# An expert stage in blocks of 256 and 128 rows, and six score banks in one attention period

## Chip, core and metric

One core of a Trainium2 chip runs the whole program in one launch. The metric is device time in microseconds (us) of that core, the median of several runs. The engines are TensorE (PE in the rows; its weight loads are PEld), VectorE (DVE), ScalarE (ACT), GpSimd (POOL) and SyncE (SP, which issues most of the DMAs).

## The reference, cut to what matters

Two layers over 2 x 2048 rows of 256: attention plus a mixture of experts, then a state-space layer plus a linear layer. The change touches the first layer only:

```python
qkv = x @ c_attn_w + c_attn_b                    # 16 heads of 16
weights = softmax(where(causal, q @ k.T * scale, -inf))
attn = weights @ v

logits = xn @ gate_w_moe + gate_b_moe            # 8 experts
tw, ti = top_k(logits, 2)
h = gelu(einsum('bsd,edf->besf', xn, w1) + b1)   # 256 -> 1024
eo = einsum('besf,efd->besd', h, w2) + b2        # 1024 -> 256
moe = einsum('besd,bse->bsd', eo, wdense)
```

## The kernel before

The program runs in five stages, each closed by a barrier of all five engines (`stage_end`). Every engine's order is written out by hand; semaphores carry what one engine needs from another.

**Stage 1** ends with the routing (L1467 to L1521). VectorE ranks the 8 logits of each of the 4096 rows, counts rows per expert with eight scans (`run`), and gives each expert whole blocks of BR = 256 rows (TB = 2 tiles of 128). `ex` holds the blocks per expert, their running sum and the first row; `place` becomes the row at which each (row, expert) pair lands, `slot`; `eid` is the table that names the expert of every block. `dv.link` issues an operation and waits for its result, `dv.mark` only issues it.

With 2 x 4096 pairs and 8 experts, NBLK = 39 blocks of 256 always suffice. All 39 are computed, whatever the counts; unfilled rows are zeros, written into `xs_d` at the head of stage 2.

**Stage 2** is the attention in NG = 8 periods of four heads each. PSUM has eight banks. TensorE, in `attention`, follows a plan made by `period_plan`: `score` units (one head, 128 keys against up to 512 queries), `pv` units (the value matmuls of the four heads of the step before, into bank 7), and units of a ring in banks 0 to 3: row maxima of the *next* period (`max`, `turn`), and `back`, four transposes that bring a finished group of 512 queries to VectorE. A period has 160 scores, in 40 steps of four. Scores use banks 4, 5 and 6 in turn (SRING = 3), so score n waits until ScalarE's exponential n - 3 (`exps`, L1108) has been taken out. On the diagonal GpSimd masks a triangle (`triangles`) before the value matmuls may start; there the scores have 512, 384, 256 and 128 columns. The last period (LAST_PLAN) has no next period, so its ring holds only the four `back` units, while banks 0 to 3 are kept for them as before. While the periods run, GpSimd scatters the normalized rows into `xs_d` by `slot`.

**Stage 3** is the expert stage. For each block TensorE transposes the two tiles (`rows_in`), ScalarE scales them into `xgT` (`columns`), TensorE multiplies by w1 in eight column groups (`hidden`, three PSUM banks in turn), ScalarE applies GELU (`gelu`), and TensorE multiplies by w2 for each tile (`down`); VectorE adds the bias (`result`). The transposes of the next block stand between the two `down` groups. SyncE loads the weights of block i + 2 (2052 KB, three buffers) when the results of block i - 1 are out, and stores each block's rows in `ys_d`.

**Stage 4** gathers each row's two expert rows and joins them; **stage 5** is the second layer.

The wait of a score and the loop of the expert stage:

```python
back = n - SRING if n >= SRING else max(k for k in range(NE) if k % SRING == n) - NE
pe.wait_ge(s_exp, g * NE + (back + 1 + NE))
o = ps[:, 4 + n % SRING, q0:CH]
...
for t in range(TB):
    down(i, t)
    if i + 1 < NBLK and t == 0:
        for k in range(KD):
            rows_in(i + 1, k)
```

Of the kernel before, what the change touches and what calls it, by code (L numbers as in the profile page):

```python
# [63 lines left out]
NBLK = (TOPK * T + E * (BR - 1)) // BR  # L64
WRING = 3
EW = KD * DF + KF * D + KF
# [66 lines left out]
SRING, PRING = 3, 8  # L133
LATE, SPARE = 2, 8
# [75 lines left out]
def build(nc, x, aw, ab, pw, pb, ln_g, ln_b, abel_w, abel_b, gate_w, gate_b, experts, b2, gens, gens_t,  # L210
          mix_w, mix_b, in_wt, conv_w, conv_b, xp_wt, dt_wt, dt_b, a_log, dd, out_wt, tern_wt, alpha, tern_b, out):
    with ExitStack() as ctx:
# [32 lines left out]
        xs_d = dram("expert_in", [NBLK * BR, D])  # L245
        ys_d = dram("expert_out", [NBLK * BR, YW])
# [22 lines left out]
        eid = sb("eid", [P, NBLK], at=m0)  # L269
# [51 lines left out]
        blk = sb("blk", [P, NBLK], at=m1)  # L321
        blki = sb("blki", [P, NBLK], I32, at=m1)
        ex = sb("ex", [P, 6, E], at=m1)
# [156 lines left out]
        def _(sp):  # L480
# [96 lines left out]
            def load_block(i, par):  # L577
                sp.dma_start(xg[:, par, :, :], rows(xs_d)[:, i * TB:(i + 1) * TB, :]).then_inc(s_xg[par], 16)
# [39 lines left out]
            for c in range(NBLK):  # L618
                sp.dma_start(rows(xs_d)[:, c * TB:(c + 1) * TB, :], zero[:, :, :].broadcast_to([P, TB, D])).then_inc(s_zd, 16)
# [22 lines left out]
            def store_block(i, par):  # L642
                sp.wait_ge(s_yb, TB * (i + 1))
                sp.dma_start(rows(ys_d)[:, i * TB:(i + 1) * TB, :], yb[:, par, :, :]).then_inc(s_ys[par], 16)

            for i in range(NBLK):
                if i + 2 < NBLK:
                    sp.wait_ge(s_tp, KD * (i + 1))
                    load_block(i + 2, i % 2)
                if i and i + 2 < NBLK:  # L650
                    sp.wait_ge(s_yr, TB * i)
                    load_experts(i + 2)
                if i:
                    store_block(i - 1, (i - 1) % 2)
# [99 lines left out]
        def _(pool):  # L754
# [25 lines left out]
            po.link(pool.iota(blki[:, :], pattern=[[1, NBLK]], base=0, channel_multiplier=0))  # L780
# [192 lines left out]
        def _(act):  # L973
# [129 lines left out]
            def exps(g, base, plan):  # L1103
                for n, (h, qc, kt, q0) in enumerate(EU):
                    if n % HG == 0:
                        act.wait_ge(s_pv, g * STEPS + (n // HG + 1))
                    act.wait_ge(s_score, g * NE + (n + 1))
                    act.activation(Pt[:, n % PRING, q0:CH], ps[:, 4 + n % SRING, q0:CH], ACT.Exp, scale=SCALE).then_inc(s_exp, 1)  # L1108
# [10 lines left out]
            def columns(i, k):  # L1119

                act.wait_ge(s_tp, 2 * i + k + 1)
                act.activation(xgT[:, k, :], ps[:, 5 + k, 0:BR], ACT.Identity,  # L1122
                               bias=lng[:, 1, k:k + 1], scale=lng[:, 0, k:k + 1]).then_inc(s_xgT, 1)
# [254 lines left out]
        def _(dve):  # L1378
# [121 lines left out]
            dv.link(dve.tensor_scalar(exi[:, 0, :], run[:, :, NT - 1], float(BR - 1), None, ALU.add))  # L1500
            dv.link(dve.tensor_single_scalar(exi[:, 1, :], exi[:, 0, :], BR.bit_length() - 1, ALU.logical_shift_right))
            dv.link(dve.tensor_copy(ex[:, 0, :], exi[:, 1, :]))
            dv.link(dve.tensor_tensor_scan(ex[:, 1, :], onet[:, 0:E], ex[:, 0, :], 0.0, ALU.mult, ALU.add))
            dv.link(dve.tensor_tensor(ex[:, 2, :], ex[:, 1, :], ex[:, 0, :], ALU.subtract))
            dv.link(dve.tensor_scalar(ex[:, 3, :], ex[:, 2, :], float(BR), None, ALU.mult))
            dv.link(dve.tensor_tensor(place, before, run[:, :, :].rearrange("p e t -> p t e"), ALU.add))
            dv.link(dve.tensor_tensor(place, place, total, ALU.subtract))
            dv.link(dve.tensor_tensor(place, place, ex[:, 3:4, :].broadcast_to([P, NT, E]), ALU.add))
            for k, sk in enumerate((s0, s1)):
# [5 lines left out]
            dv.mark(dve.tensor_copy(blk[:, :], blki[:, :]))  # L1515
            dv.link(dve.memset(eid[:, :], 0.0))
            for e in range(E):
                dv.link(dve.scalar_tensor_tensor(out=eid[:, :], in0=blk[:, :], scalar=ex[:, 1, e:e + 1], in1=eid[:, :],
                                                 op0=ALU.is_ge, op1=ALU.add))
            dv.link(dve.tensor_scalar(eid[:, :], eid[:, :], float(E - 1), None, ALU.min))  # L1520
            dv.link(dve.tensor_copy(eidi[:, :], eid[:, :]))  # L1521
# [61 lines left out]
            def result(i, t):  # L1583

                par, n = i % 2, TB * i + t
# [4 lines left out]
                dve.tensor_tensor(y, ps[:, 3 + t, 0:D], b2b[:, i % WRING, :], ALU.add).then_inc(s_yr, 1)  # L1590
# [5 lines left out]
            for i in range(NBLK):  # L1596
                for t in range(TB):
# [162 lines left out]
        def _(pe):  # L1760
# [148 lines left out]
            def attention(g, gm, base, plan, par, loads, between=()):  # L1909

                r, done = 0, 0
                for step, u in enumerate(plan):
# [4 lines left out]
                    if u[0] == "score":  # L1917
# [27 lines left out]
                    if base + r >= MRING:  # L1945
# [32 lines left out]
            def rows_in(i, k):  # L1978
# [4 lines left out]
                for t in range(TB):  # L1983
# [3 lines left out]
            def hidden(i, f):  # L1987
# [5 lines left out]
                if n > 2:  # L1993
                    pe.wait_ge(s_gelu, n - 2)
                for k in range(KD):
                    last = mm(ps[:, n % 3, 0:BR], w1[:, i % WRING, k, f * P:(f + 1) * P], xgT[:, k, :], k == 0, k == KD - 1)
                last.then_inc(s_hid, 1)

            def down(i, t):

                if i:
                    pe.wait_ge(s_yr, TB * (i - 1) + t + 1)
                for f in range(KF):
                    if t == 0:
                        pe.wait_ge(s_gelu, i * KF + f + 1)
                    last = mm(ps[:, 3 + t, 0:D], hT[:, f, t * P:(t + 1) * P], w2[:, i % WRING, f, :], f == 0, f == KF - 1)
# [4 lines left out]
            for i in range(NBLK):  # L2011
                for f in range(KF):
                    hidden(i, f)
                for t in range(TB):
# [244 lines left out]
```

## Time and profile before

| | us |
|---|---|
| median of 3 runs | 2938.51 (2934.3 to 2939.07) |
| the profiled execution: time | 2936.24 |
| the profiled execution: span | 2934.5 |
| last attention period, about | 1100 to 1193 |
| expert stage | 1198 to 1757 |
| stage 4, about | 1757 to 1900 |
| stage 5 | from 1900 |

The span runs from the first instruction to the last; all times of rows count from its start. A row of the instructions in order of time begins with its start and with the time from the first start to the last end of the instructions that it joins (x and their number). Matmuls overlap, so the pace is read from starts, not from durations. Each fp32 matmul is recorded twice, each time with a weight load. In brackets stands how long the engine was idle before, and what it waited for.

### The profile page before, as it was taken

The numbers are of one execution on the slowest core, as the hardware profiler recorded it, in microseconds if no ns is written. First come the engines' busy times: TensorE is split into PE (matmuls) and PEld (weight loads), VectorE is DVE, ScalarE is ACT, GpSimd is POOL, SyncE is SP. The second block draws the span as 40 slices with busy tenths as digits, with TensorE's granted clock in tenths as the row PEclk, the third lists the DMA queues.
The fourth block names the chain that finished last, engine by engine and source line by source line (L and its number), as shares of the span: only waits on it lengthen the run. The fifth ranks groups of instructions, "written<-read, shape, count | busy, mean of one in ns | idle before, by whom it ended". The sixth has DMA issues, their size and how long they took to land.

```text
span 2934.5 us, 39118 instructions
## 1 busy us (share of the span) xinstructions
PE 2582.6 (88%) x12534; PEld 1297.8 (44%) x12534; DVE 2057.8 (70%) x4263; ACT 1665.9 (57%) x3091; POOL 1216.8 (41%) x1354
## 2 busy tenths in 40 slices
PE   6889899999999998899999996867888888888865
PEld 4555433333333332688888885722222222222212
DVE  7689688889889880111111115728999999999997
ACT  4631466666666668433333333347867767768662
POOL 4330122222222222000000008528988879889885
PEclk9999999999999999999999997978789788798777
DMA  6676323323323301255555537526666666666663
GB/s 213 199 170 188 109 41 61 61 42 62 60 41 64 58 20 37 87 195 201 197 194 191 189 121 228 167 70 157 173 153 173 154 168 175 151 176 169 151 169 93
DMA packets 219944, 390.96 MB, mean 133 GB/s; under 512 B 56777, under 2 KB 156748, under 8 KB 214748
## 3 DMA queue, kind: packets, MB, share of 16 engines
q1 hardware_dynamic: 213596, 371.66, 47.1%
q0 software_dynamic: 6144, 16.82, 1.8%
q8 instruction: 100, 1.64, 0.2%
q14 instruction: 104, 0.85, 0.1%
HBM read 304.61 MB, written 83.79 MB: 132 GB/s over the span
## 4 chain that ended last, share of the span: by engine, by line
PE 49%; DVE 23%; issue 8%; ACT 7%; POOL 5%; DMA 3%; SPq 0%; POOLq 0%; ACTq 0%; DVEq 0%
PE ps L1762 47%; DVE hh L1735 9%; DVE mp L1540 5%; DVE ps L1722 3%; POOL Ch L954 3%; DMA dA<-step_rows 2%; ACT Pt L1108 1%; DVE ps L1537 1%; ACT dA L1304 1%; POOL yg L863 1%; PE ps L1960 1%; PE ps L1984 1%; DMA yg<-expert_out,slot 0%; DVE zs L1744 0%; DVE x1e L1657 0%
## 5 line engine op out<-in xcount | busy, mean ns | idle before, releaser
L1108 ACT ACTIVATE Pt<-ps 128x512 f32<-128x512 f32 (+3 forms) x1280 | 593.4, 539 | 246.7 <-PE ps L1762 244.8
L1540 DVE TENSOR_REDUCE mp<-ps 128x1 f32<-128x512 f32 (+3 forms) x1152 | 642.2, 596 | 35.8 <-PE ps L1762 29.8
L954 POOL TENSOR_TENSOR Ch<-hh,Cb 128x1024 f32<-128x1024 f32 x256 | 604.5, 2363 | 46.4 <-DVE hh L1735 46.4
L1762 PE MATMUL ps<-qk 99*128 99x512 bf16 (+7 forms) x2560 | 582.7, 353 | 37.8 <-ACT Pt L1108 17.1
L1735 DVE TENSOR_TENSOR_SCAN hh<-dA,hst,ps 128x512 f32<-128x512 f32 x384 | 471.4, 1265 | 0.0
L830 POOL TENSOR_SCALAR_AFFINE_SELECT Pt<-Pt 128x128 f32<-128x128 f32 x512 | 145.8, 293 | 723.7 <-ACT Pt L1108 713.1
L1762 PEld LDWEIGHTS ps<-qk 96*128 96x128 bf16 (+1 forms) x2560 | 214.0, 98 | 500.6 <-DVE mp L1540 213.4
L1304 ACT ACTIVATE dA<-dA,A 128x512 f32<-128x512 f32 x512 | 338.0, 713 | 151.1 <-DMA dA<-step_rows 148.5
L1722 DVE TENSOR_TENSOR ps<-ps,Bb 128x512 f32<-128x512 f32 x512 | 326.5, 684 | 60.7 <-PE ps L1762 59.4
L1590 DVE TENSOR_TENSOR yb<-ps,b2b 128x256 f32<-128x256 f32 x78 | 33.2, 425 | 459.0 <-PE ps L1762 459.0
L1762 PE MATMUL ps<-Pt,vg 128*32 128x512 f32 (+3 forms) x2560 | 303.1, 546 | 2.8 <-POOL Pt L830 2.8
L863 POOL DMA_INDIRECT yg<-expert_out,slot x64 | 61.5, 962 | 587.7 <-SPq L468 569.2
L1127 ACT ACTIVATE hT<-ps,we 128x256 f32<-128x256 f32 x312 | 148.0, 474 | 241.6 <-PE ps L1762 241.6
L1762 PE MATMUL ps<-we,hT 128*128 128x256 f32 x1248 | 282.0, 379 | 0.0
L1762 PE MATMUL ps<-xgT,we 128*128 128x256 f32 x1248 | 277.6, 381 | 0.8 <-ACT xgT L1122 0.8
L1762 PEld LDWEIGHTS ps<-xgT,we 128*128 128x128 f32 x1248 | 238.3, 191 | 33.9 <-issue 1.2
L1762 PEld LDWEIGHTS ps<-we,hT 128*128 128x128 f32 x1248 | 234.2, 190 | 30.3
L1762 PE MATMUL ps<-Ch,fold 128*32 128x512 f32 x1024 | 170.8, 746 | 59.7 <-DVE hh L1735 56.9
L1762 PE MATMUL ps<-dtx,pick 32*128 32x512 f32 x1024 | 183.0, 760 | 39.5 <-DVE hh L1735 39.4
L1537 DVE CUSTOM_DVE_ANT_0 ps<-ps,mask_q 128x128 f32<-128x128 f32 x512 | 148.1, 294 | 28.0 <-PE ps L1762 24.8
L1762 PE MATMUL ps<-xin,inw 128*128 128x512 f32 x256 | 135.1, 657 | 35.1 <-ACT zs L1282 19.4
L1735 DVE TENSOR_TENSOR_SCAN hh<-dA,ps 128x512 f32<-128x512 f32 x128 | 149.3, 1203 | 4.7 <-ACT dA L1304 4.7
(289 smaller groups left out, 2984.0 us busy)
## 6 DMA issues: line engine op xcount, KB each, us to landing
dA<-step_rows SPq DMA_DIRECT2D x256, 512.0 KB, 4.7
we<-in_experts SPq DMA_DIRECT2D x39, 2052.0 KB, 7.8
qk<-qk_parts SPq DMA_DIRECT2D x192, 128.0 KB, 5.2
qk_parts<-q SPq DMA_DIRECT2D x32, 384.0 KB, 3.0
expert_out<-yb SPq DMA_DIRECT2D x39, 257.0 KB, 8.9
expert_in<-zero SPq DMA_DIRECT2D x39, 256.0 KB, 4.9
xg<-expert_in SPq DMA_DIRECT2D x39, 256.0 KB, 2.7
step_rows<-dt SPq DMA_DIRECT2D x128, 64.0 KB, 3.5
```

Of the source, the lines that this page charges most:

```text
L830: pool.affine_select(out=t, in_=t, compare_op=ALU.is_ge, fill=0.0, base=0, pattern=[[1, P]], channel_multiplier=-1).then_inc(s_tri, 1)
L863: pool.indirect_dma_start(yg[:, c % DEEP, t, k, :], None, ys_d[:, :], bass.IndirectOffsetOnAxis(ap=slot[:, i, k:k + 1], axis=0)).then_inc( ...
L954: pool.tensor_tensor(Ch[:, k % 6, :, :], hh[:, k % HRING, :, :], Cb[:, par:par + 1, :].broadcast_to([P, 2, CH]), ALU.mult).then_inc(s_Ch, 1)
L1108: act.activation(Pt[:, n % PRING, q0:CH], ps[:, 4 + n % SRING, q0:CH], ACT.Exp, scale=SCALE).then_inc(s_exp, 1)
L1127: act.activation(hT[:, f, :], ps[:, (i * KF + f) % 3, 0:BR], ACT.Gelu, bias=b1[:, i % WRING, f:f + 1]).then_inc(s_gelu, 1)
L1304: ins = act.activation(dA[:, k % ARING, a, :], dA[:, k % ARING, a, :], ACT.Exp, scale=A[:, d, g:g + 1])
L1537: ins = dve.tensor_tensor_reduce(out=own, in0=own, in1=mask_q[:, :], scale=1.0, scalar=MASKED, op0=ALU.add, op1=ALU.max, accum_out=mp[:, q ...
L1540: ins = dve.tensor_reduce(part, slot[:, 0:plain], AX.X, ALU.max)
L1590: dve.tensor_tensor(y, ps[:, 3 + t, 0:D], b2b[:, i % WRING, :], ALU.add).then_inc(s_yr, 1)
L1722: dve.tensor_tensor(b, b, Bb[:, par, :], ALU.mult).then_inc(s_Bu, 1)
L1735: ins = dve.tensor_tensor_scan(hh[:, k % HRING, a, :], dA[:, k % ARING, a, :], ps[:, 2 * (k % XRING) + a, :], start, ALU.mult, ALU.add)
L1762: return pe.matmul(o, lhsT, rhs, start=start, stop=stop, **kw)
```

## The change

The first PAIRS = 32 blocks keep 256 rows; ONES = 7 more have one tile of 128 rows each, so the number of blocks stays 39 and the number of tiles falls from 78 to 71. An expert gets whole pairs first, and a last tile of 128 where its count of tiles is odd; if the pairs need more than 32 blocks or fewer, the table moves pairs into the other kind. A short block computes 128 columns in `hidden`, one `down` group, and its next block's transposes stand ahead of that group. In the last attention period the scores use six banks (4, 5, 6, 0, 1, 2) and the four `back` units all use bank 3.

```diff
-NBLK = (TOPK * T + E * (BR - 1)) // BR
+PAIRS = TOPK * T // BR
+ONES = E - 1
+NBLK = PAIRS + ONES
+TILES = PAIRS * TB + ONES
+def tiles_of(i):
+    return TB if i < PAIRS else 1
+def first_tile(i):
+    return TB * min(i, PAIRS) + max(0, i - PAIRS)
...
+LAST_BANKS, LAST_BACK = (4, 5, 6, 0, 1, 2), 3
+def score_bank(n, plan):
+    return LAST_BANKS[n % len(LAST_BANKS)] if plan is LAST_PLAN else 4 + n % SRING
...
-                sp.dma_start(xg[:, par, :, :], rows(xs_d)[:, i * TB:(i + 1) * TB, :]).then_inc(s_xg[par], 16)
+                sp.dma_start(xg[:, par, 0:tiles_of(i), :], rows(xs_d)[:, first_tile(i):first_tile(i + 1), :]).then_inc(s_xg[par], 16)
...
-                sp.wait_ge(s_yb, TB * (i + 1))
-                sp.dma_start(rows(ys_d)[:, i * TB:(i + 1) * TB, :], yb[:, par, :, :]).then_inc(s_ys[par], 16)
+                sp.wait_ge(s_yb, first_tile(i + 1))
+                sp.dma_start(rows(ys_d)[:, first_tile(i):first_tile(i + 1), :], yb[:, par, 0:tiles_of(i), :]).then_inc(s_ys[par], 16)
...
-                    sp.wait_ge(s_yr, TB * i)
+                    sp.wait_ge(s_yr, first_tile(i))
                     load_experts(i + 2)
...
-                act.activation(hT[:, f, :], ps[:, (i * KF + f) % 3, 0:BR], ACT.Gelu, bias=b1[:, i % WRING, f:f + 1]).then_inc(s_gelu, 1)
+                n = tiles_of(i) * P
+                act.activation(hT[:, f, 0:n], ps[:, (i * KF + f) % 3, 0:n], ACT.Gelu, bias=b1[:, i % WRING, f:f + 1]).then_inc(s_gelu, 1)
...
             def ring(gm, gx, base, plan):
 
                 for r, u in enumerate(ring_of(plan)):
-                    slot = ps[:, r % MRING, :]
+                    slot = ps[:, r % MRING if plan is not LAST_PLAN else LAST_BACK, :]
...
-                        back = n - SRING if n >= SRING else max(k for k in range(NE) if k % SRING == n) - NE
-                        pe.wait_ge(s_exp, g * NE + (back + 1 + NE))
-                        o = ps[:, 4 + n % SRING, q0:CH]
+                        ring = len(LAST_BANKS) if plan is LAST_PLAN else SRING
+                        if SRING <= n < ring:
+                            pe.wait_ge(s_free, base)
+                        else:
+                            back = n - ring if n >= ring else max(k for k in range(NE) if k % SRING == n) - NE
+                            pe.wait_ge(s_exp, g * NE + (back + 1 + NE))
+                        o = ps[:, score_bank(n, plan), q0:CH]
...
+                    if plan is LAST_PLAN:
+                        bank = LAST_BACK
+                        pe.wait_ge(s_free, base + r)
+                    elif base + r >= MRING:
                         pe.wait_ge(s_free, base + (r - MRING + 1))
...
+                cols_in = tiles_of(i) * P
                 for k in range(KD):
-                    last = mm(ps[:, n % 3, 0:BR], w1[:, i % WRING, k, f * P:(f + 1) * P], xgT[:, k, :], k == 0, k == KD - 1)
+                    last = mm(ps[:, n % 3, 0:cols_in], w1[:, i % WRING, k, f * P:(f + 1) * P], xgT[:, k, 0:cols_in], k == 0, k == KD - 1)
...
-                for t in range(TB):
-                    down(i, t)
-                    if i + 1 < NBLK and t == 0:
+                for t in range(tiles_of(i)):
+                    if i + 1 < NBLK and t == tiles_of(i) - 1:
                         for k in range(KD):
                             rows_in(i + 1, k)
+                    down(i, t)
```

TensorE's queue in the expert stage, one block before (`idf,xg` are transposes, `we,hT` the w2 matmuls, `xgT,we` the w1 matmuls):

```order
L1762 MATMUL ps<-we,hT 128x256 x8
L1984 MATMUL ps<-idf,xg 128x128 x4
L1762 MATMUL ps<-we,hT 128x256 x8
L1762 MATMUL ps<-xgT,we 128x256 x16
L1762 MATMUL ps<-we,hT 128x256 x8
```

and after, from the last pair block into the first short ones:

```order
L1816 MATMUL ps<-xgT,we 128x256 x16
L1816 MATMUL ps<-we,hT 128x256 x8
L2045 MATMUL ps<-idf,xg 128x128 x2
L1816 MATMUL ps<-we,hT 128x256 x8
L1816 MATMUL ps<-xgT,we 128x128 x16
L2045 MATMUL ps<-idf,xg 128x128 x2
L1816 MATMUL ps<-we,hT 128x256 x8
```

A short block has half the w1 columns, one w2 group in place of two, and two transposes, which now precede that group.

VectorE's queue in the routing, before, from the scans (`run`) to `place` (here `top`):

```order
L1498 SCALAR_TENSOR_TENSOR run<-onet,ps 128x32 x8
L1500 TENSOR_SCALAR exi<-run 128x8
L1501 TENSOR_SCALAR exi<-exi 128x8
L1502 CAST ex<-exi 128x8
L1503 SCALAR_TENSOR_TENSOR ex<-onet,ex 128x8
L1504 TENSOR_TENSOR ex<-ex 128x8
L1505 TENSOR_SCALAR ex<-ex 128x8
L1506 TENSOR_TENSOR top<-ps,run 128x256
L1507 TENSOR_TENSOR top<-top,ps 128x256
L1508 TENSOR_TENSOR top<-top,ex 128x256
```

and after, the last seven of the 19 short operations and what follows them:

```order
L1540 SCALAR_TENSOR_TENSOR ex<-over,ex 128x8
L1542 TENSOR_SCALAR ex<-ex 128x8
L1543 SCALAR_TENSOR_TENSOR ex<-ex,over 128x8
L1545 TENSOR_TENSOR ex<-ex 128x8
L1546 TENSOR_TENSOR ex<-ex 128x8
L1547 TENSOR_TENSOR ex<-ex 128x8
L1548 TENSOR_TENSOR top<-ps,run 128x256
L1549 TENSOR_TENSOR top<-top,ps 128x256
L1550 TENSOR_TENSOR top<-top,ex 128x256
L1551 TENSOR_TENSOR top<-top,ex 128x256
L1552 TENSOR_TENSOR top<-top,ex 128x256
L1553 TENSOR_TENSOR top<-top 128x256
```

Six short operations have become 19 (12 by `link`, seven by `mark`), and three more operations over 256 elements stand behind them. Further on, the table `eid` is built by ten operations (two over 320 and 376 elements) in place of an eight-fold chained pass with four operations around it.

TensorE's queue at the start of the last attention period, before, with the semaphores that it waits for:

```order
L1960 MATMUL ps<-idf,oT 128x128 [waits s_oT,s_free]
L1960 MATMUL ps<-idf,oT 128x128 x3
L1762 MATMUL ps<-qk 128x512 [waits s_exp,s_mrow0]
L1762 MATMUL ps<-qk 128x512 [waits s_exp] x3
L1762 MATMUL ps<-qk 128x384 [waits s_exp] x4
L1762 MATMUL ps<-Pt,vg 32x512 [waits s_oT,s_vg,s_tri]
```

and after:

```order
L2021 MATMUL ps<-idf,oT 128x128 [waits s_oT,s_free]
L2021 MATMUL ps<-idf,oT 128x128 x3
L1816 MATMUL ps<-qk 128x512 [waits s_exp,s_mrow0]
L1816 MATMUL ps<-qk 128x512 [waits s_exp] x2
L1816 MATMUL ps<-qk 128x512 [waits s_free]
L1816 MATMUL ps<-qk 128x384 [waits s_free] x2
L1816 MATMUL ps<-qk 128x384 [waits s_exp] x2
L1816 MATMUL ps<-Pt,vg 32x512 [waits s_oT,s_vg,s_tri]
```

Scores 3, 4 and 5 now wait for VectorE (`s_free`: all ring units of the periods before taken out); from score 6 on the exponential waited for is six back, not three. The order of the matmuls themselves is unchanged.

## Rows read from the trace of the kernel before

**Rows 1.** The head of the page: span and instructions.
```profile
span 2934.5 us, 39118 instructions
```

**Rows 2.** Busy time by window: length, PE, PEld, DVE, ACT, POOL; clock, DMA share, GB/s.
```profile
1100.00:1197.00 97.00, 80.76 (x497) 20.71 (x495) 3.41 (x10) 74.43 (x164) 25.78 (x73) 0.96 0.10 29
1198.00:1757.00 559.00, 558.07 (x2651) 490.92 (x2652) 97.79 (x231) 189.07 (x391) 0.00 (x0) 0.99 0.54 180
```

**Rows 3.** Instructions in order of time: start, extent, engine, line, operation; one expert block.
```profile
1301.66 7.07 PE L1762 MATMUL ps<-xgT,we 128*128 128x256 f32 x32
...
1303.01 0.35 SPq L627 DMA_DIRECT2D we<-in_experts  x1
...
1304.45 0.47 ACT L1127 ACTIVATE hT<-ps,we 128x256 f32<-128x256 f32 x1 [0.39 <-PE ps L1762]
...
1308.57 3.62 PE L1762 MATMUL ps<-we,hT 128*128 128x256 f32 x16
...
1312.02 0.60 PE L1984 MATMUL ps<-idf,xg 128*128 128x128 f32 x4
...
1312.46 3.62 PE L1762 MATMUL ps<-we,hT 128*128 128x256 f32 x16
```

**Rows 4.** Instructions in order of time: steps late in the last attention period.
```profile
1182.13 2.06 ACT L1108 ACTIVATE Pt<-ps 128x512 f32<-128x512 f32 x4 [0.39 <-PE ps L1762]
...
1182.79 0.39 PE L1762 MATMUL ps<-qk 99*128 99x512 bf16 x1 [0.32 <-ACT Pt L1108]
...
1183.11 1.06 PE L1762 MATMUL ps<-Pt,vg 128*32 128x512 f32 x8
...
1184.11 0.82 PE L1762 MATMUL ps<-qk 99*128 99x512 bf16 x3
1184.59 2.06 ACT L1108 ACTIVATE Pt<-ps 128x512 f32<-128x512 f32 x4 [0.39 <-PE ps L1762]
...
1186.99 1.64 ACT L1108 ACTIVATE Pt<-ps 128x384 f32<-128x384 f32 x4 [0.34 <-PE ps L1762]
```

**Rows 5.** Who waited for whom, 1108 to 1198 us: total, times, longest.
```profile
ACT Pt L1108 <- PE ps L1762: 16.2, 34, 1.3
```

**Rows 6.** The chain that ended last, in order of time: start, length; the routing.
```profile
192.19 1.01 DVE run L1498 x8
...
193.22 0.18 DVE exi L1500
...
194.46 0.61 DVE top L1506
...
195.55 0.44 DVE top L1508
...
198.70 0.18 DVE blk L1515
...
201.76 0.03 DVEq L468
```

**Rows 7.** Matmuls of 128 fp32 columns in order of time; costliest groups: weight loads.
```profile
328.96 0.49 PE L1762 MATMUL ps<-gt,ones_s 128*128 128x128 f32 x2 [2.72 <-DVE gt L1575]
328.96 0.71 PE L1762 MATMUL ps<-gt,ones_s 128*128 128x128 f32 x4 [2.72 <-DVE gt L1575]
328.96 0.52 PEld L1762 LDWEIGHTS ps<-gt,ones_s 128*128 128x128 f32 x4 [3.12 <-DVE gt L1575]
L1762 PEld LDWEIGHTS ps<-xgT,we 128*128 128x128 f32 x1248 | 238.3, 191 | 33.9 <-issue 1.2
```

**Rows 8.** DMA issues, 1303 to 1317.25 (KB, us to landing); busy time by window.
```profile
we<-in_experts SPq DMA_DIRECT2D x1, 2052.0 KB, 7.9
1303.50:1310.50 7.00, 7.00 (x34) 6.16 (x33) 0.00 (x0) 3.32 (x7) 0.00 (x0) 1.00 0.93 308
```

**Rows 9.** Instructions in order of time: the start of the last attention period.
```profile
1100.49 0.42 DVE L1566 TENSOR_TENSOR ao<-ps,rec 128x256 f32<-128x256 f32 x1
...
1101.06 2.35 PE L1762 MATMUL ps<-qk 99*128 99x512 bf16 x5 [0.32 <-ACT Pt L1108]
```

More of the change, by code:

```diff
@@ L1499, in _ @@
             dv.settle()
[L1500 to L1504, printed above, removed]
@@ L1505, in _ @@
-            dv.link(dve.tensor_scalar(ex[:, 3, :], ex[:, 2, :], float(BR), None, ALU.mult))
+            pairs, count, pairs_to, pair_row, single, single_to, number, single_row, split, spill = (ex[:, i, :] for i in range(10))
+            dv.link(dve.tensor_scalar(exi[:, 0, :], run[:, :, NT - 1], float(P - 1), None, ALU.add))
+            dv.link(dve.tensor_single_scalar(exi[:, 1, :], exi[:, 0, :], P.bit_length() - 1, ALU.logical_shift_right))
+            dv.link(dve.tensor_single_scalar(exi[:, 0, :], exi[:, 1, :], 1, ALU.logical_shift_right))
@@ new lines, in _ @@
+            dv.link(dve.tensor_copy(ex[:, 0:2, :], exi[:, :, :]))
+            dv.mark(dve.tensor_tensor_scan(pairs_to, onet[:, 0:E], pairs, 0.0, ALU.mult, ALU.add))
+            dv.mark(dve.scalar_tensor_tensor(out=single, in0=pairs, scalar=-2.0, in1=count, op0=ALU.mult, op1=ALU.add))
+            dv.link(dve.tensor_scalar(split, pairs, float(BR), None, ALU.mult))
+            dv.mark(dve.tensor_tensor_scan(single_to, onet[:, 0:E], single, 0.0, ALU.mult, ALU.add))
+            dv.mark(dve.tensor_scalar(over[:, 0:1], pairs_to[:, E - 1:E], -float(PAIRS), 0.0, ALU.add, ALU.max))
@@ new lines, in _ @@
+            dv.mark(dve.tensor_scalar(over[:, 1:2], pairs_to[:, E - 1:E], float(BR), -float(TILES * P), ALU.mult, ALU.add))
+            dv.link(dve.tensor_tensor(pair_row, pairs_to, pairs, ALU.subtract))
+            dv.mark(dve.tensor_scalar(pair_row, pair_row, float(BR), None, ALU.mult))
+            dv.link(dve.tensor_tensor(number, single_to, single, ALU.subtract))
+            dv.link(dve.scalar_tensor_tensor(out=number, in0=over[:, 0:1].broadcast_to([P, E]), scalar=float(TB), in1=number,
+                                             op0=ALU.mult, op1=ALU.add))
@@ new lines, in _ @@
+            dv.mark(dve.tensor_scalar(single_row, number, float(P), float(PAIRS * BR), ALU.mult, ALU.add))
+            dv.link(dve.scalar_tensor_tensor(out=spill, in0=number, scalar=float(ONES), in1=over[:, 1:2].broadcast_to([P, E]),
+                                             op0=ALU.is_ge, op1=ALU.mult))
+            dv.link(dve.tensor_tensor(single_row, single_row, spill, ALU.add))
+            dv.link(dve.tensor_tensor(single_row, single_row, split, ALU.subtract))
+            dv.link(dve.tensor_tensor(single_row, single_row, pair_row, ALU.subtract))
@@ L1513, in _ @@
                 dv.link(dve.tensor_copy(wt[:, k, :], sm[:, 4 + k, :]))
[L1515 to L1521, printed above, removed]
+            past = top[:, 0:2, :, :].rearrange("p k t e -> p (k t) e")[:, 0:NBLK + 1 + ONES, :]
+            by_pair, by_single = slice(0, NBLK + 1), slice(NBLK + 1, NBLK + 1 + ONES)
+            dv.link(dve.tensor_copy(blk[:, :, :], blki[:, :, :]))
+            dv.mark(dve.tensor_tensor(past[:, by_pair, :], blk[:, by_pair, :].broadcast_to([P, NBLK + 1, E]),
+                                      ex[:, 2:3, :].broadcast_to([P, NBLK + 1, E]), ALU.is_ge))
+            dv.link(dve.scalar_tensor_tensor(out=blk[:, by_single, 0], in0=over[:, 0:1].broadcast_to([P, ONES]), scalar=-float(TB),
+                                             in1=blk[:, by_single, 0], op0=ALU.mult, op1=ALU.add))
+            dv.link(dve.tensor_tensor(past[:, by_single, :], blk[:, by_single, :].broadcast_to([P, ONES, E]),
+                                      ex[:, 5:6, :].broadcast_to([P, ONES, E]), ALU.is_ge))
+            dv.link(dve.tensor_reduce(eid[:, :], past, AX.X, ALU.add))
+            own, other = eid[:, PAIRS:NBLK], eid[:, by_single]
+            dv.link(dve.tensor_tensor(own, own, other, ALU.subtract))
+            dv.link(dve.scalar_tensor_tensor(out=own, in0=blk[:, by_single, 0], scalar=0.0, in1=own, op0=ALU.is_lt, op1=ALU.mult))
+            dv.link(dve.tensor_tensor(own, own, other, ALU.add))
+            dv.link(dve.tensor_scalar(eid[:, 0:NBLK], eid[:, 0:NBLK], float(E - 1), None, ALU.min))
+            dv.link(dve.tensor_copy(eidi[:, :], eid[:, 0:NBLK]))
             stage_end(dve, 1)
@@ L1982, in rows_in @@
                     pe.wait_ge(s_xgT, KD * i)
-                for t in range(TB):
+                for t in range(tiles_of(i)):
                     last = pe.transpose(ps[:, 5 + k, t * P:(t + 1) * P], xg[:, i % 2, t, k * P:(k + 1) * P], idf[:, :])
```

41 lines of the change are left out of this document (24 added, 17 removed).

## Prediction

> **What bounds the kernel now.** I read the page's head first, then the table of stages by window, then inside two stages the instructions in order of time. The profiled execution spans 2934.5 us [rows 1]. The change touches three places, each with a limit of its own, so the global shares say little.
>
> Expert stage, 1198 to 1757 us: TensorE is busy for 558.07 of 559.00 us at a granted clock of 0.99 (full level, 2.4 GHz, save its first microseconds) [rows 2]. Nothing else counts there: what TensorE sheds, the stage sheds. One block, from 1301.66 on: 32 records of w1 until 1308.57 (6.91), 16 records of w2 until 1312.02 (3.45), four transposes until 1312.46 (0.44), 16 records of w2 again (3.45): 14.25 us [rows 3]. Each fp32 matmul shows as two records; a record of 256 columns takes 6.91 / 32 = 0.216 us, at 2.4 GHz two cycles a column.
>
> Last attention period, about 1100 to 1193 us: neither engine is full, TensorE 80.76 of 97, ScalarE 74.43 [rows 2]. ScalarE's four exponentials of a step start at 1182.13, the next four at 1184.59: a step of 2.46 us, of which ScalarE works 2.06 and sits idle 0.39 for TensorE [rows 4]. All its waits of this kind between 1108 and 1198 us come to 16.2 us in 34 places [rows 5]. The cause is in the rows: with three banks, score 4 of a step (1182.79) waits for the first exponential; then TensorE goes into the value matmuls (1183.11) and brings the next scores only from 1184.11, when ScalarE has run dry.
>
> Routing, 192 to 202 us: VectorE's short operations stand one behind the other on the chain until the barrier at 201.8 [rows 6]. What is added there is paid in full.
>
> **The change part by part.**
>
> *Expert blocks.* 39 blocks stay, but the last seven hold one tile. Each sheds 16 of its 32 w2 records: 3.45 us. It sheds two of four transposes: 0.22 us. Its w1 records keep their number and go from 256 to 128 columns; this shape (128x128 fp32 weights, 128 fp32 columns) runs once before: four records, 0.71 us in all, 0.49 us for the first two, so (0.71 - 0.49) / 2 = 0.11 us each, with one weight load per record [rows 7]. So 32 x 0.11 = 3.5 us in place of 6.91. A short block: 3.55 + 0.22 + 3.45 = 7.22 us; saved 14.25 - 7.22 = 7.03, times seven: **49.2 us**. The pair blocks run in the old order, so they cost what they did.
>
> What must stay hidden: GELU. Four w1 records now take 0.44 us for one GELU; at 256 columns it takes 0.47 [rows 3], and half the columns should make it shorter, but if it stayed at 0.47 it would be the pace: 8 x 0.03 = 0.2 us a block, under 2 us in all. The three banks of w1 results stay. The transposes for the next block now stand ahead of the only w2 group, so ScalarE makes xgT ready while that group's 3.45 us run.
>
> Weights: 2052 KB for each block, whatever its size, issued 1.35 us into a block (1303.01) for the block after next, landing after 7.9 us, so 9.3 us into the block [rows 3, 8]. Two short blocks last 14.4 us: covered by 5 us, less what the small bias row behind them takes. But the 16 DMA engines are 0.93 busy while the weights run [rows 8], that is about 0.93 x 7 = 6.5 us of a 7.22 us block for the weights, and inputs, outputs and bias come on top. So the queue is near its limit, for five loads only (34 to 38); I allow 0 to 4 us for it and take 0, since the margin of a whole block is consumed only little by little. Stores and input loads are half as long and have a block of slack.
>
> *Six banks.* Score n waits for exponential n - 6 in place of n - 3, so all four scores of a step can stand ready before the value matmuls start; ScalarE has some 2 us of work while these take 1.0. Then the step is the larger of two: ScalarE alone needs 2.06 us from its first start to its last end, less what the next one's start overlaps; TensorE alone, three score gaps of 0.215 (0.82 for three, the last of 0.39), the handover from the last score to the value matmuls 0.32 (1182.79 to 1183.11), these and the way back 1.00 (1183.11 to 1184.11): 1.97 us [rows 4]. I take 1.97 us, 0.48 less (0.40 if the 2.06 hold). 18 of the 40 steps have the pitch of 2.46, the one shown is the last of them: 8.7 us. On the diagonal the first step is 2.40 us long (1184.59 to 1186.99) [rows 4], the others shorter, and there the value matmuls wait for GpSimd's masks, which six banks don't move: I take 0.45 for the first and 0.7 for the others together, 1.15 for each of three diagonals, and 0.4 for the two steps around each eviction, where ScalarE also carries 0.6 us of eviction: 4.6 us. Sum **13.3 us**. Bounds: 16.2 above (every wait of [rows 5]); below, 5, if the handover costs more than read and the diagonals give nothing. For the first diagonal of the period I count nothing.
>
> The new wait on the DVE ring stands ahead of score 3 of the period. Behind it, on TensorE, is the whole period. VectorE finishes the last unit of the period before at 1100.91 (0.42 from 1100.49), and score 3 went out at 1101.06 before [rows 9]: nothing lost. The outputs' ring of one bank is used four times in 90 us. What is late after this period: GpSimd's last mask and the barrier, which follow the last exponential as before and move up with it.
>
> *Routing.* Between run and place, 19 short operations replace six (0.207 us each when chained: 193.22 to 194.46 is 1.24). 12 are chained: 2.5 us; seven unchained go at the pitch of the scans, 1.01 / 8 = 0.13: 0.9. So 3.4 against 1.24: +2.2. Three more operations over 256 elements at 0.45: +1.35. The block table shrinks from eight chained passes (198.70 to 201.76 is 3.06) to ten operations, two of them over 320 and 376 elements (0.5 and 0.57 by the row of 256 elements): 2.8, so -0.25 [rows 6]. Sum **+3.3 us** (2.5 to 4.5). GpSimd's two extra iotas lie in the program's head, far ahead of their reader. The zero fill and the first load are shorter by seven tiles, off the chain.
>
> **Sum.** The profiled execution took 2936.24 us: -49.2 - 13.3 + 3.3 gives 2877.0, so **2877 us**. It lies 2.3 us under the median of the runs shown and inside their spread; I leave that in the range.
>
> **Rivals.**
>
> *The weight load becomes the bound of the short w1 records.* A load takes 0.19 us by its own row [rows 7], more than the 0.11 us of a record. If loads did not overlap, w1 would last 32 x 0.19 = 6.1 us and a block 9.75; saved 31.5 us: 2895. For it: half the columns hide half as much. Against: in the row of four, loads of 0.19 follow one another at (0.52 - 0.19) / 3 = 0.11 us, so they overlap. The Trainium skill ("TensorE: Matmul & The Clock Gate", section "Back-to-back issue gap") says that in a stream of load and matmul pairs both set the pace, about 81 ns at 128 columns; with two passes in a record, an estimate by that page is 0.16 us a record, a block of 8.9 us and 2889 us in all. The trace's 0.11 us speaks against it, on four records only. Chance 0.10 for 2885 to 2895.
>
> *The last period keeps its pace*, since TensorE was 0.83 busy anyway and a handover may hide there: 2890 if nothing is gained. Chance 0.10.
>
> *Slower than before: the short blocks starve for weights.* Each load is issued when its buffer comes free, two blocks ahead. If a load took L us from the start of a block, five short blocks would wait; the stage loses what it gained (with the period's gain and the routing, 59 us) only from (59 / 5) + 14.4 = 26 us a load, against 9.3 read above: at L = 28 it would be 2946 us. Chance 0.02.
>
> *It doesn't do what it says*: excluded by the order of the instructions, where seven short blocks and the new waits on the ring stand.
>
> **How the numbers follow.** Forecast 0.76, for 2868 to 2884: it takes in what routing (1 us either way), banks (+8 / -3), weights (+4) and the spread of the runs (2 either way) leave open, not all at their ends at once. Rivals 0.10, 0.10, 0.02; 0.02 for the unforeseen at no change. Range 2867 to 2891. A measurement of this kernel can tell about 0.2%, 6 us, from no change; every case but the last two lies beyond: faster 0.96, same 0.02, slower 0.02.
>
> **What would show it.** Right: 32 blocks at 14.25 us and seven at 7.2 with TensorE still full and at full clock; ScalarE's waits on TensorE in the last period down from 16.2 us to some 4; steps of 1.97; the barrier after routing at 205.1 in place of 201.8. Wrong: gaps between w1 records over 0.11, TensorE idle ahead of a short block (weights), steps near 2.4 or a value matmul waiting longer for the masks.

## The result, and the profile after

| | before, us | after, us |
|---|---|---|
| median | 2938.06 (2933.91 to 2939.64, 8 runs) | 2874.15 (2869.03 to 2881.82, 8 runs) |
| profiled execution: time / span | 2936.24 / 2934.5 | 2875.0 / 2873.3 |

The ratio after to before is 0.9785, with a 95% interval of 0.9773 to 0.9797: faster by 63.9 us. The prediction was 2877, so it lies 2.8 us too high and the time is inside both ranges given. Its three terms are each off by an amount of their own, and one claim of it failed: that the first diagonal of the last period gives nothing.

Both profiled spans, cut at the same events (first scan of the routing, barrier behind it, first and last exponential, first transposes of the expert stage, first gather of stage 4), give this account:

| stretch | before | after | difference | predicted |
|---|---|---|---|---|
| up to the first scan | 192.19 | 194.46 | +2.27 | - |
| scans to the barrier (routing) | 9.77 | 12.37 | +2.60 | +3.3 |
| from there to the first exponential | 128.90 | 127.46 | -1.44 | - |
| seven periods | 769.55 | 769.42 | -0.13 | - |
| last period | 91.70 | 76.51 | -15.19 | -13.3 |
| last exponential to the expert stage | 5.98 | 6.08 | +0.10 | - |
| expert stage | 563.86 | 515.28 | -48.58 | -49.2 |
| stages 4 and 5 | 1172.55 | 1171.69 | -0.86 | - |

The stretches that the change is not aimed at come to -0.06 us together; one by one they differ by up to 2.3 us, so that they cancel is luck. The +2.27 at the head is put down to chance: the ten profiles of the experiments below, with old and new routing code alike, have their first scan between 192.54 and 193.86.

**Expert stage.** Instructions in order of time, from the last w2 group of the last pair (start, extent, engine, line, operation), after:

```profile
1643.18 3.62 PE L1816 MATMUL ps<-we,hT 128*128 128x256 f32 x16
...
1646.63 3.73 PE L1816 MATMUL ps<-xgT,we 128*128 128x128 f32 x32
...
1647.28 3.50 ACT L1153 ACTIVATE hT<-ps,we 128x128 f32<-128x128 f32 x8 [3.20 <-PE ps L1816]
...
1650.21 0.38 PE L2045 MATMUL ps<-idf,xg 128*128 128x128 f32 x2
...
1650.42 3.62 PE L1816 MATMUL ps<-we,hT 128*128 128x256 f32 x16
...
1653.88 3.73 PE L1816 MATMUL ps<-xgT,we 128*128 128x128 f32 x32
```

They answer to [rows 3]. By starts, 32 w1 records take 1650.21 - 1646.63 = 3.58 us, 0.112 each (0.11 predicted from four); the two transposes 0.21; the 16 w2 records 3.46. One short block is 1653.88 - 1646.63 = 7.25 us, against 7.22 predicted. From GELU to GELU, 30 blocks of the pairs are 14.25 us apart (the first is 15.76 from the second, partly at the lower clock) and the short blocks 7.24 to 7.25. Busy time of the engines over the stage and over the short blocks, against [rows 2] and [rows 8] (length, PE, PEld, DVE, ACT, POOL; clock, DMA share, GB/s):

```profile
1186.00:1701.00 515.00, 510.16 (x2526) 452.14 (x2526) 90.21 (x213) 180.62 (x391) 0.00 (x0) 0.99 0.57 192
1646.60:1693.50 46.90, 46.90 (x332) 44.42 (x332) 8.89 (x21) 24.08 (x67) 0.00 (x0) 1.00 0.79 273
```

In the short blocks TensorE is busy for all of 46.90 us: no wait for weights, for GELU or for xgT. (In the first window the missing 5 us lie in the stage's first and last microseconds.)

**Last period.** Instructions in order of time in full steps, after, against [rows 4]:

```profile
1162.63 6.49 ACT L1132 ACTIVATE Pt<-ps 128x512 f32<-128x512 f32 x13
1163.61 0.55 PEld L1816 LDWEIGHTS ps<-qk 99*128 99x128 bf16 x4 [0.84 <-ACT Pt L1132]
1163.62 1.03 PE L1816 MATMUL ps<-qk 99*128 99x512 bf16 x4
1164.58 0.16 PEld L1816 LDWEIGHTS ps<-Pt,vg 128*32 128x32 f32 x8 [0.42 <-ACT Pt L1132]
1164.58 1.07 PE L1816 MATMUL ps<-Pt,vg 128*32 128x512 f32 x8
1165.58 0.55 PEld L1816 LDWEIGHTS ps<-qk 99*128 99x128 bf16 x4 [0.84 <-ACT Pt L1132]
1165.58 1.04 PE L1816 MATMUL ps<-qk 99*128 99x512 bf16 x4
```

Four scores now stand in one row, then the value matmuls, then the next four: 1165.58 - 1163.62 = 1.96 us a step, and ScalarE's exponentials run without a gap. Who ScalarE waited for (total, times, longest), from 1111, which is as far into the period as 1108 was in [rows 5], and the busy time in full steps:

```profile
ACT Pt L1132 <- PE ps L1816: 3.6, 8, 0.7
```

```profile
1162.00:1172.00 10.00, 10.00 (x63) 2.41 (x61) 0.00 (x0) 10.00 (x22) 0.00 (x0) 1.00 0.18 54
```

16.2 us in 34 waits have become 3.6 in 8. But both TensorE and ScalarE are now busy for 10.00 of 10.00 us, so this view cannot say which of them sets the 1.966 us; an experiment below does.

**Routing.** The chain in order of time (start, length), against [rows 6]:

```profile
194.46 1.01 DVE run L1524 x8
...
196.32 0.17 DVE ex L1531
196.49 0.07 DVE ex L1532
196.56 0.09 DVE ex L1533
196.65 0.02 issue
196.68 0.17 DVE ex L1534
...
198.43 0.62 DVE top L1548
...
203.93 0.20 DVE blk L1562
...
206.40 0.20 DVE eidi L1575
```

The short operations last from 195.47 to 198.43, 2.96 us, where they were 1.26; the block table takes 2.70 (203.93 to 206.63) in place of 3.06.

### The profile page after: what moved, and what is told of

Read it like the earlier page. It is cut to its first block, busy times and chain, and to the rows that moved or that the text cites. A ratio compares the mean times of both kernels' runs of the same rounds, so it can differ in the third digit from the quotient of the medians.

```text
span 2873.3 us, 38854 instructions
## 1 busy us (share of the span) xinstructions
PE 2529.0 (88%) x12408; PEld 1262.1 (44%) x12408; DVE 2051.2 (71%) x4256; ACT 1655.9 (58%) x3091; POOL 1217.6 (42%) x1356
## 4 chain that ended last, share of the span: by engine, by line
PE 49%; DVE 21%; issue 9%; ACT 7%; POOL 6%; DMA 2%; POOLq 0%; SPq 0%; ACTq 0%; DVEq 0%
PE ps L1816 48%; DVE hh L1789 8%; DVE mp L1594 5%; DVE ps L1776 3%; POOL Ch L978 3%; ACT Pt L1132 2%; POOL yg L887 2%; DVE ps L1591 1%; ACT dA L1330 1%; DMA dA<-step_rows 1%; PE ps L2021 1%; PE ps L2045 1%; DVE zs L1798 0%; ACT te L1280 0%; ACT te L1283 0%
## 5 line engine op out<-in xcount | busy, mean ns | idle before, releaser
L1816 PE MATMUL ps<-qk 99*128 99x512 bf16 (+7 forms) x2560 | 574.4, 353 | 27.8 <-DVE mp L1594 13.1
L1153 ACT ACTIVATE hT<-ps,we 128x256 f32<-128x256 f32 (+1 forms) x312 | 141.7, 454 | 224.3 <-PE ps L1816 220.4
L1816 PE MATMUL ps<-we,hT 128*128 128x256 f32 x1136 | 256.9, 380 | 0.0
L1816 PE MATMUL ps<-xgT,we 128*128 128x256 f32 (+1 forms) x1248 | 254.9, 363 | 0.8 <-ACT xgT L1147 0.8
L1816 PEld LDWEIGHTS ps<-xgT,we 128*128 128x128 f32 x1248 | 222.7, 192 | 28.3 <-issue 1.2
L1816 PEld LDWEIGHTS ps<-we,hT 128*128 128x128 f32 x1136 | 213.2, 190 | 26.9
```

Source lines behind the costliest of these rows:

```text
L1153: act.activation(hT[:, f, 0:n], ps[:, (i * KF + f) % 3, 0:n], ACT.Gelu, bias=b1[:, i % WRING, f:f + 1]).then_inc(s_gelu, 1)
L1816: return pe.matmul(o, lhsT, rhs, start=start, stop=stop, **kw)
```

## The experiments

The numbers of steps and stretches are worked out as in the tables above, from the starts of the exponentials and GELUs.

**1. Each half alone.** The changed kernel with the scores of the last period back in three banks, and the kernel before with nothing but the banks changed:

```diff
-    return LAST_BANKS[n % len(LAST_BANKS)] if plan is LAST_PLAN else 4 + n % SRING
+    return 4 + n % SRING
```

```diff
+LAST_BANKS, LAST_BACK = (4, 5, 6, 0, 1, 2), 3
...
-                        o = ps[:, 4 + n % SRING, q0:CH]
+                        o = ps[:, score_bank(n, plan), q0:CH]
```

> The change with its banks undone: three score banks in the last period as before, short blocks and the new routing kept. My theory: the parts add, so 49 us less for seven blocks of 7.25 and some 3 more for routing: 2938 - 46 = 2892 us, and the last period as long as before (91.7 us from its first exponential to the last one's end). Rival: the earlier start of the expert stage brings part of its gain by itself (loads, clock), then this run lies off 2892 by more than 5 us. In the trace, routing from its first scan to the barrier should last 12.2 us (9.6 before); if the 2.3 us by which the changed kernel came later to that scan belong to the change, they are here too, and if they are chance, they need not be.

> The kernel before with six score banks in the last period alone. My theory: 13 to 15 us less, 2923 to 2925 us; the period from first to last exponential 76.5 to 78.5 us in place of 91.7, full steps 1.97 us. Of the 15.2 us that the changed kernel's trace shows, about 1.9 lie in the first diagonal, where the lower clock lasted 3.4 us in place of 6.8; if that comes with the banks (TensorE busier), it is here too, if by chance, the period is about 78.4. Rival: the gain comes from the shorter zero fill or the other rows in memory and not from the banks: then under 5 us.

Measured, against 2937.7 us: experts alone 2889.03 us, ratio 0.983 (0.9813 to 0.9846), so -48.7; banks alone 2923.77 us, ratio 0.9952 (0.9936 to 0.9969), so -13.9. Together -62.6, against -63.9 for both: within the intervals the two parts add up. In the first the expert stage lasts 514.64 us and the last period 91.65, in the second 565.38 and 75.96: each edit acts in its own stage only.

**2. Does the weight queue bind?** Fifteen short blocks behind 28 pairs, so thirteen weight loads follow one another at 7.25 us:

```diff
-PAIRS = TOPK * T // BR
-ONES = E - 1
+PAIRS = TOPK * T // BR - 4
+ONES = E - 1 + 8
```

> The same 71 tiles as 28 pair blocks and 15 short ones, 43 blocks: four more weight loads, and 15 short blocks in a row, each with its 2052 KB. Bound by TensorE alone: 28 x 14.25 + 15 x 7.245 = 507.7 us of blocks against 506.8 with seven short ones, so 875 + 2000 = about 2875 us, within 2 us of the changed kernel. Rival, the weight queue: if a short block's transfers need more than 7.25 us of the engines (my reading of the rows was 6.5 for the weights and some 1 for the rest), the margin of one block is used up over a dozen blocks, later short blocks stretch to 7.6 to 8.5 us with TensorE waiting ahead of w1, and the run is 3 to 10 us slower than the changed kernel.

Measured: 2877.31 us, ratio 0.9792 (0.9776 to 0.9808). The short blocks, in one window:

```profile
1587.00:1695.00 108.00, 108.00 (x748) 101.86 (x747) 19.05 (x45) 53.88 (x148) 0.00 (x0) 1.00 0.86 304
1587.00:1630.00 43.00, 43.00 (x300) 40.57 (x299) 7.62 (x18) 21.83 (x60) 0.00 (x0) 1.00 0.91 316
```

TensorE never waits in 108 us, though the 16 DMA engines are 0.91 busy in the first 43 of them. The time is 3.2 us above that of the changed kernel, where at most 2 were expected and the rival had 3 to 10; but the intervals overlap, and the rows show none of the rival's waits or longer blocks. The expert stage is 516.68 us, 1.4 longer than with seven; four pairs less and eight short blocks more are 8 x 7.245 - 4 x 14.25 = +0.96 by the blocks alone, and the other 0.4 lie in the stage's first block (16.18 us from GELU to GELU in place of 15.76). The queue costs nothing at this pace, and by the lengths of the blocks more short ones in place of pairs win nothing.

**3. What is a w1 record of 128 columns made of?** The seven short blocks with 64 columns in w1 and GELU:

```diff
-                n = tiles_of(i) * P
+                n = BR if i < PAIRS else P // 2
...
-                cols_in = tiles_of(i) * P
+                cols_in = BR if i < PAIRS else P // 2
```

> The changed kernel, but the seven short blocks send 64 columns instead of 128 through w1 and GELU (half of their rows are left uncomputed). It asks whether the 0.112 us of a w1 record of 128 columns is columns (128 x 2 cycles at 2.4 GHz) or the pace of the weight loads. Theory A, columns: a record takes 0.055 us, GELU of 64 columns becomes the pace at some 0.3 to 0.37 us for four records, w1 takes 2.4 to 3 us and a short block 6.1 to 6.6 instead of 7.245: 5 to 8 us in all. Theory B, the loads set the pace from about here: records stay at 0.10 to 0.11 us, the short block at 7.0 to 7.2, at most 2 us in all.

```profile
1647.08 3.68 PE L1816 MATMUL ps<-xgT,we 128*128 128x64 f32 x32
...
1650.49 0.26 PEld L2045 LDWEIGHTS ps<-idf,xg 128*128 128x128 f32 x2
1650.60 0.39 PE L2045 MATMUL ps<-idf,xg 128*128 128x128 f32 x2
...
1654.28 3.68 PE L1816 MATMUL ps<-xgT,we 128*128 128x64 f32 x32
```

Half the columns take 3.52 us (1647.08 to 1650.60) in place of 3.58, a block 7.20 in place of 7.25. All of the gain is in one place: the first two records start 0.055 us apart in place of 0.109; from the second on the starts are 0.112 us apart, with 64 columns as with 128. So it is not the columns that set the pace, and GELU does not either: one takes 0.31 us, and ScalarE is idle 0.13 us before the next. Theory B holds: the weight loads, whose own starts are 0.112 us apart in both kernels, set it, and 128 columns (0.107 us at two cycles a column) do not quite fill it. A fixed price of every pair of load and matmul would look the same here, but four bf16 scores of 128 columns in the changed kernel (from 1178.83), each with its own load, start 0.056 us apart; so the floor of 0.112 belongs to fp32 pairs. That it is the load in them, and not another cost of fp32, follows by exclusion only. The whole time was taken once, 2872.51 us, and decides nothing.

**4. Which engine sets a full step of 1.966 us?** The exponentials of the 24 steps off the diagonal over half their columns:

```diff
+                    end = CH // 2 if plan is LAST_PLAN and q0 == 0 and kt < TPC * qc else CH
-                    act.activation(Pt[:, n % PRING, q0:CH], ps[:, score_bank(n, plan), q0:CH], ...
+                    act.activation(Pt[:, n % PRING, q0:end], ps[:, score_bank(n, plan), q0:end], ...
```

> The changed kernel with the exponentials of the 24 full steps of the last period over 256 columns instead of 512 (the other half is left as an earlier period wrote it). Theory A, ScalarE sets the full steps since the change (four exponentials at 0.4915 us are 1.966, the step that was measured): TensorE then shows its own pace, below 1.95 us, some 1.85 (four scores at 0.213 and 1.0 us of value matmuls), and the period loses 2 to 4 us. Theory B, TensorE's 1.97 us set it, as the sum of the prediction had it: the steps stay at 1.96 to 1.98, with ScalarE idle 0.7 us in each.

```profile
1160.73 1.21 ACT L1133 ACTIVATE Pt<-ps 128x256 f32<-128x256 f32 x4 [0.75 <-PE ps L1817]
...
1162.21 0.55 PEld L1817 LDWEIGHTS ps<-qk 99*128 99x128 bf16 x4 [0.84 <-ACT Pt L1133]
1162.21 1.04 PE L1817 MATMUL ps<-qk 99*128 99x512 bf16 x4
1162.70 1.21 ACT L1133 ACTIVATE Pt<-ps 128x256 f32<-128x256 f32 x4 [0.75 <-PE ps L1817]
```

ScalarE is now idle 0.75 us of each step, and the step is still 1.965 us: theory B, TensorE's own pace. The 2.5 us that the period lost (73.18 against some 75.7) came from the steps around evictions, which went from 2.40, 1.91 and 2.28 us to 1.55, 1.78 and 2.41. The row of the weight load can mislead: its "0.84 <-ACT" stands word for word in both kernels, though here the exponentials are long done. It is the load's turn in TensorE's own queue, not a wait for ScalarE.

**5. Fewer banks.** Four instead of six:

```diff
-LAST_BANKS, LAST_BACK = (4, 5, 6, 0, 1, 2), 3
+LAST_BANKS, LAST_BACK = (4, 5, 6, 0), 3
```

> Four score banks in the last period in place of six, all else as changed. My theory: a step is the larger of ScalarE's four exponentials (1.91 us) and TensorE's own work (1.97), once the last score of a step no longer waits for the first exponential of the same step; a fourth bank does that, so full steps are 1.97 to 2.0 us and the run is within 2 us of the changed kernel. Rival: depth counts, since the value matmuls hold TensorE for 1 us: with four banks steps lie between, 2.1 to 2.3 us, and the run is 3 to 7 us slower than the changed kernel.

Measured: 2875.3 us, ratio 0.9785 (0.9769 to 0.9801); full steps 1.965 to 1.966, period 75.75 us. Four banks, one step of scores, are enough; the fifth and sixth bring nothing.

**6. What is left on the diagonal?** The last period without masks, then with its evictions on VectorE, then with every second mask there too:

```diff
-            triangles(NG - 1, range(CPB - 1))
-            triangles(NG - 1, (CPB - 1,))
...
-                        if kt >= TPC * qc:
+                        if kt >= TPC * qc and plan is not LAST_PLAN:
```

> The changed kernel without GpSimd's masks in the last period (the triangle above the diagonal is left unmasked there); value matmuls on the diagonal wait for the exponentials instead. Theory A, the masks hold the diagonal: its steps of 2.03, 1.27 to 1.56 and 1.22 to 1.51 us lose 0.3 us or more each, and the period of 75.5 to 76.5 us gets 2 to 4 us shorter. Theory B, on the diagonal ScalarE waits for scores that wait for a handover on TensorE, and masks are in time: under 1 us. The end of the period, where the last value matmul waits for the last mask, gets about 1 us shorter by either. If the first diagonal shows the lower clock for 3.4 us or for none, that is not from the masks.

```diff
+                if plan is not LAST_PLAN:
+                    evict(g, CPB - 1, base, plan)
...
+                    if plan is LAST_PLAN:
+                        dve.wait_ge(s_pv, gx * STEPS + (LAST_STEP[u[1]] + 1 + 2))
+                        dve.tensor_copy(oT[:, :], ps[:, 7, :]).then_inc(s_oT, 1)
```

> The changed kernel with the four evictions of the output bank in the last period done by VectorE, which works 2.3 of 76 us there, instead of ScalarE. Theory A, ScalarE is the pace: the three steps around each of three evictions (2.40, 1.91 and 2.28 us, 6.59 together) become three of 1.966, 0.69 us less each, 2.1 us in all (period 73.5 to 74.5 instead of 75.7). Theory B, the first value matmul after an eviction waits for it on whichever engine it is, and TensorE has no slack to catch up: under 0.7 us. Either is too small for the whole time (0.07%) and is read from the steps.

```diff
+                        for n in DIAGONAL:
+                            _, c, _, q0 = EU[n]
+                            if c == u[1] and n % 2:
+                                dve.wait_ge(s_exp, gx * NE + (n + 1 + NE))
+                                t = Pt[:, n % PRING, q0:q0 + P]
+                                dve.tensor_tensor(t, t, cap[:, :], ALU.min).then_inc(s_tri2, 1)
```

> The changed kernel with the evictions of the last period on VectorE (as in the run before of this name) and every second mask of that period on VectorE too (a minimum with a tile that is zero above the diagonal and very large below, in place of GpSimd's select). Theory A: the diagonal steps lose most of what leaving the masks out gave (2.8 us of steps, 2.3 us at the end of the period) and the evictions give their 2.0 us, so the period lasts 71.5 to 72.5 us instead of 75.7 and the stretch from its last exponential to the end of the expert stage loses some 1 us: 2869 to 2871 us for the whole. Theory B: VectorE's mask takes longer than GpSimd's or both queue for the same exponential: the steps stay, 2872 to 2873 us.

| last period, us | one diagonal | around an eviction | whole |
|---|---|---|---|
| six banks, full clock (banks alone, first diagonal) | 1.92, 2.03, 1.27, 1.51 | 2.40, 1.91, 2.28 | 75.96 |
| without masks | 1.92, 1.57, 1.27, 1.06 | 2.40, 1.91, 2.29 | 72.92 |
| evictions on VectorE | 1.93, 2.03, 1.27, 1.51 | 1.93, 1.91, 2.17 | 73.71 |
| and every second mask | 1.92, 1.90, 1.27, 1.38 | 1.92, 1.91, 2.18 | 72.81 |

Of the diagonals the first is shown. Masks hold steps two to four of each by 0.8 to 0.9 us together (theory A, 2.8 us in all with the last). Without them the stretch behind the period got 2.3 us shorter as well, more than the 1 us expected; there GpSimd's last scatter too is no longer queued behind masks, and the two were not told apart. Evictions on VectorE give 2.0 us, as theory A has it (0.58 at each of three evictions where 0.69 were expected, 0.3 in the last diagonal), although VectorE's copy takes longer (0.69 against 0.63 us, rows below). That ScalarE is the pace, as theory A put it, holds for the steps around evictions only; the full steps are TensorE's, by experiment 4. Half the masks on VectorE give only 0.9 us of the 2.8, and by the end of the expert stage nothing more: the 71.5 to 72.5 us expected were missed. A mask takes 0.29 us on either engine (last fence), and the value matmuls wait for the one that follows the last exponential; a second engine takes away the queue, not that mask. Evictions after and on VectorE, and masks on both engines:

```profile
1113.13 0.63 ACT L1125 ACTIVATE oT<-ps 128x512 f32<-128x512 f32 x1
```

```profile
1108.05 8.07 ACT L1132 ACTIVATE Pt<-ps 128x512 f32<-128x512 f32 x16 [0.72 <-PE ps L1820]
...
1109.10 0.69 DVE L1586 COPY oT<-ps 128x512 f32<-128x512 f32 x1 [7.26 <-PE ps L1820]
```

```profile
1104.42 0.29 POOL L860 TENSOR_SCALAR_AFFINE_SELECT Pt<-Pt 128x128 f32<-128x128 f32 x1 [0.69 <-ACT Pt L1138]
1104.78 0.29 DVE L1596 TENSOR_TENSOR Pt<-Pt,cap 128x128 f32<-128x128 f32 x1 [0.62 <-ACT Pt L1138]
1105.12 0.16 PEld L1833 LDWEIGHTS ps<-Pt,vg 128*32 128x32 f32 x8 [1.21 <-DVE Pt L1596]
```

The last of these kernels is timed at 2871.28 us, ratio 0.977 (0.9756 to 0.9783). Its interval overlaps that of the changed kernel, so the whole time does not tell them apart; the steps do, by 2.9 us at the same clock (75.7 to 72.8).

**7. The lower clock at the start of the last period.** The kernel before once more:

> The kernel before, profiled once more, for the granted clock at the start of the last period. Two profiles with three banks showed the lower level for 6.8 us there (first four steps 1.93, 3.37, 2.55 to 2.59, 1.55 us), eight with four or six banks for 3.4 us (one) or not at all (seven). Theory A, it belongs to three banks: it is there again and the steps are the same. Theory B, chance: the second step is near 2.19 us, as on the other diagonals, and the clock is full.

Busy time and clock of 4 us near the start of the period, in the kernel before once more (from 2.7 us into it), after (from 0.3), and with the banks alone (from 0.7):

```profile
1104.00:1108.00 4.00, 3.89 (x21) 0.79 (x20) 0.00 (x0) 2.11 (x7) 1.92 (x8) 0.50 0.34 118
```

```profile
1104.00:1108.00 4.00, 3.49 (x14) 0.77 (x13) 0.22 (x1) 3.31 (x8) 2.34 (x8) 0.57 0.57 152
```

```profile
1103.00:1107.00 4.00, 3.03 (x25) 0.93 (x24) 0.00 (x0) 3.65 (x10) 2.50 (x9) 1.00 0.67 164
```

With three banks the granted clock was at the lower level (0.50, 1.2 GHz) for 6.8 us in three profiles of three (first four steps 1.93, 3.37, 2.55 to 2.59, 1.55 us). With four or six banks it was so for 3.4 us in one profile of nine, after's own, and not at all in eight. Theory A is borne out as a matter of counts. What about three banks brings the lower level on was not shown. It cannot be the number of banks alone: in the 4 us before the period TensorE was busy for 2.46 to 2.47 us in all twelve profiles, and the clock fell 0.7 to 0.8 us into the period in all four that show the lower level. Up to there, TensorE had done the same in after's profile as in the eight where the clock stayed up (0.53 us busy in the period, score 3 at 0.56 to 0.57 us).

## Why the prediction came out as it did

**Experts, -49.2 predicted, -48.6 measured.** Each step of the sum stands: w1 3.58 us (3.5), transposes 0.21 (0.22), w2 3.46 (3.45), pairs unchanged at 14.25. Seven blocks at 14.25 - 7.245 are 49.0; the rest is the stage's start, whose first block was 0.7 us longer than before at the lower clock. GELU was hidden as claimed, and it did become shorter (0.37 us at 128 columns). The weight queue was "near its limit" by the share of the DMA engines, and its 0 was right: 15 short blocks ran without a wait at 0.91.

**The weight load as rival.** Its price did not come, but its mechanism is close: with 128 columns or fewer the load sets the pace (by exclusion, experiment 3), at 0.112 us and not at the 0.19 us of a load's own row, so loads overlap. The Trainium skill ("TensorE: Matmul & The Clock Gate", section "Back-to-back issue gap") says that in a stream of load and matmul pairs both set the spacing. The trace agrees: 64 columns go no faster than 128. The prediction's estimate of 0.16 us a record, from that section's figure of about 81 ns at 128 columns taken twice, is not what these fp32 records show: 0.112 us, some 0.056 a pass.

**Banks, -13.3 predicted, -15.2 measured.** By the starts of the exponentials:

| | predicted | measured |
|---|---|---|
| 18 full steps, 2.457 | -8.7 | -7.9 |
| second to fourth diagonal | -3.45 | -3.6 |
| two steps at each of three evictions | -1.2 | -1.8 |
| first diagonal | 0 | -1.9 |

The step of 1.97 us that came out of TensorE's gaps is right, and for the reason given: experiment 4 leaves it at 1.965 with ScalarE half idle. ScalarE's bound was not 2.06 but 1.92 us (four exponentials in a row at the start of a diagonal), so it lies only 0.04 us under TensorE's. The full steps gave 0.8 less since three of the 18 stand behind an eviction and took 2.28. What failed is the claim that the first diagonal of the period gives nothing: it gave 1.9 us, and 2.7 in the run with the banks alone (6.73 us in place of 9.44). The long steps there, 3.37 and 2.59 us, were left out of the sum without a row of their own, although [rows 2] showed a clock of 0.96 over the period. The gain has two parts. On a later diagonal steps two to four went from 5.50 to 4.81 us, and the 0.7 us that the sum took for them there would have held for the first one too. The rest, if the later diagonals stand for the first, is TensorE at half its clock, for 6.8 us before, 3.4 after and not at all with the banks alone: 1.2 us of the 1.9, and 2.0 of the 2.7. That the new wait on the DVE ring costs nothing holds: from the first exponential to the second group of four, 1.927 us before and 1.923 after.

**Routing, +3.3 predicted, +2.6 measured.** The mechanism is right, a size was off. 12 chained operations at 0.20 us and seven unchained at 0.06 to 0.09, where 0.13 was taken from the scans: +1.7 in place of +2.2. The three longer ones gave +1.26 (1.35), the table -0.36 (-0.25). The barrier came at 206.6 and not at the 205.1 of the signs, as the head ended 2.3 us later.

**The other rivals.** The last period did not keep its pace. Short blocks did not starve: the loads were covered at twice the number of blocks. (At 28 us a load that rival's sum gives 2945 us, not 2946.) The runs spread from 2869 to 2882 us, so the 2.8 us between forecast and median measure nothing. The errors of the terms are read from the two profiles: the experts gave 0.6 us less than forecast, the banks 1.9 more, and routing cost 0.7 less. That they come to only 2.0 us together is in part luck, as the first works against the other two.

## What to carry to other kernels

Where one engine is full, cost an edit by the distance between starts of its records, and look for the floor under them: at 128 fp32 columns the weight load, as far as experiment 3 shows, is that floor here, so cutting the columns of w1 further stops paying. Where two engines hand work to and fro, a ring as deep as one whole step (four banks) lets each run at its own pace, and halving the work of one of them on the chip tells which pace is left. Steps that are long only at a stage's start may be a clock, not a cost: read the granted clock there before counting them as fixed.

## What was not expected of the hardware

The granted clock's lower level at the start of the last period, 6.8 us in three profiles of three with three banks and none in eight of nine with more, went with the number of banks; why is open. In experiment 2 the DMA engines ran at 0.91 busy with loads of 2052 KB landing in 8.4 us (median) and TensorE never waiting. And fp32 weight loads of 0.19 us each kept a pace of 0.112 us, whether 64 or 128 columns followed them.
